# An int4 attention layer whose weights are made during the first two tiles, with PE in place of POOL for peaks and with split Gram matmuls

## The chip, the core and the metric

The kernel runs on one core of a Trainium2 chip. Its engines are PE (TensorE: matmuls, transposes; PEld is its weight load), DVE (VectorE), ACT (ScalarE), POOL (GpSimd) and SP (SyncE, which here only issues DMAs). Each has its own instruction stream; they meet through semaphores. SBUF and PSUM are on-chip memories of 128 partitions; matmul results land in PSUM, in banks of 2 KB per partition. The metric is the device time of one execution in microseconds (us).

## The reference

One post-norm decoder layer over x (16 sequences of 64 tokens, width 512):

```python
x = layernorm(x + attn(x))             # 32 query heads, 8 key/value heads of 128, causal
x = layernorm(x + xattn(x, ctx, ctx))  # linear attention: softmax of q over features, of k over tokens
x = layernorm(x + ffn(x))              # ternary weights
...
def _dequant_matmul(x, qw, scales):
    w = (qw.astype(jnp.float32) - ZERO) * jnp.repeat(scales, GS, axis=0)
    return x @ w
...
q = _apply_rope(q, cos, sin); k = _apply_rope(k, cos, sin)
attn = softmax(where(causal, q @ k^T / sqrt(HD), min)); out = _dequant_matmul(attn @ v, qw_o, scales_o)
...
context = jnp.einsum('bhdn,bhen->bhde', kh, vh)        # the Gram product
out = jnp.einsum('bhde,bhdn->bhen', context, qh)       # then Wo, bo, and a norm over features with g
...
thr = jnp.mean(w_abs) * THRESH_FACTOR                  # bitlinear of gate, up, down
wq = jnp.sign(w) * (w_abs > thr).astype(w.dtype)
```

## The kernel before

The 1024 tokens are 8 **tiles** of 128, the 32 query heads 8 **groups** of 4 that share a key and a value head. A **unit** is the weights of one group g and one contraction block k: 1280 columns (512 of queries, 128 of the key, 128 of the value, 512 of the output projection). It is held as two f16 parts, high and low, so that three f16 matmuls stand for one of higher precision. Four functions run one after the other.

`prepare_block` makes all 32 units. SP loads the integers into the unit's own place; PE spreads the unit's scale row over the partitions (`scale_ps`, L138); DVE computes (integer - 8) x scale into `w32` (L179); ACT writes the high part (L291); POOL writes the low part of three units of a group (L309), DVE of the fourth (L186). Beside it DVE takes the largest |x| of each tile's rows (L192), POOL's `partition_all_reduce` (L314) carries peaks across partitions, the cross stage's weights are split in two f16 parts, and wv and wo are folded into `u`.

`attention_block` has 64 steps, tile by tile, in each tile group by group. Step n holds, on PE in this order: the projection of step n, `pj`, 60 matmuls (L508), and `v_ps`, 12 (L515); the transposes of step n-2's probabilities (L522); the scores of n-1 (L530); the product with v of n-2, `pv` (L539); the output projection of n-3 into `oacc` (L550). On DVE: rope by `by_cos` (L625) and `by_sin` (L628), mask of the scores (L635), `neg_max` (L642), `c_lo` (L647), `rcp` (L657), a share of FFN weight work, and `qk_lo` (L616). On ACT: `qk_hi` (L708), `probs_t` (L712), `c_hi` (L716), the copy of v (L722) and four exponentials (L730). On POOL: `rot` (L742) and the product of the probabilities with `rcp` (L748). A step's `pj` is read by its rope before the next projection may write it. The FFN weight work is in three phases: tiles 0 to 2 sum |w| (L661), two chunks of 512 columns a step; tile 3 makes thresholds and the context's peak (two all-reduces, L753 and L756); tiles 4 to 7 quantise (L598, L603), two chunks in 24 of 32 steps. SP loads chunks into `ffn_in`, two halves. Residual (L679) and LayerNorm (L684 to L692) of a tile follow in the steps after it. Most tiles run in loops.

`cross_block` has eight slots per tile. PE makes key and query logits (L904, L910), transposes (L932, L939), `gm`, the Gram product of context and exponentials (L923), `m` (L949) and `attend` (L893); DVE takes maxima and sums (L984 to L1005), ACT the exponentials. `ffn_block` is not touched.

## Time and profile before

| what | us |
|---|---|
| median of 3 runs | 1146.48 (1144.38 to 1146.68) |
| the profiled execution | 1146.67, its span 1144.90 |
| `prepare_block`, to the first projection | 118.70 |
| `attention_block`, to the first operation of the next | 568.50 |
| `cross_block` | 278.20 |
| `ffn_block` | 179.50 |
| PE, DVE, ACT, POOL busy over the span | 997.5, 811.4, 500.2, 353.3 |

The profile is one execution, seen by the hardware profiler. A row of the timeline gives start and duration of an instruction, its engine, line, operation, what it writes and reads, and in brackets the engine's idle time before it with what ended it. A row that ends in x4 is several in succession. Matmuls overlap, so the distance between starts tells more than the duration.

### The profile page before, as it was taken

Reading aid. Unit: us, or ns where it says so; the run is one execution under the profiler, and the core shown is the slowest. Engines: PE = TensorE matmul, PEld = TensorE weight load, DVE = VectorE, ACT = ScalarE, POOL = GpSimd, SP = SyncE. Lnnn points to the kernel's source line nnn. Section 1 sums busy time; section 2 is a strip of 40 time slices with the busy share of each in tenths; the row PEclk is TensorE's granted clock in tenths of the full one; section 3 lists DMA queues with packets and bytes.
Section 4 is the critical chain, followed back from the end, with each engine's and each line's share of the span. In section 5 each row is a group of like instructions: output and inputs, shape, how many; then the busy total and the mean of one; then the engine's idle time right before and its main releaser. Section 6 shows DMA issues by size and latency. Waiting matters only on the chain. (4 is left out here: it accounts for less than half of the span.)

```text
span 1144.9 us, 25062 instructions
## 1 busy us (share of the span) xinstructions
PE 997.5 (87%) x9098; PEld 655.9 (57%) x9104; DVE 811.4 (71%) x1443; ACT 500.2 (44%) x1274; POOL 353.3 (31%) x298
## 2 busy tenths in 40 slices
PE   3253699999989899999999978999999996999997
PEld 1010677777666677666767745666666663444443
DVE  7686587878747588887888857788898873443434
ACT  2254234343423343334333327777788762430330
POOL 2498222222212232222222224444555441000000
PEclk9999999999999999999999998999999997999999
DMA  9581122222111022231222303121111110000000
GB/s 305 187 316 61 57 93 65 86 73 83 57 52 52 25 86 83 73 111 37 87 78 85 103 29 89 56 66 60 64 28 40 64 43 10 1 1 28 10 1 37
DMA packets 43637, 82.41 MB, mean 72 GB/s; under 512 B 5712, under 2 KB 14288, under 8 KB 43568
## 3 DMA queue, kind: packets, MB, share of 16 engines
q1 hardware_dynamic: 41904, 80.22, 21.1%
q10 hardware_dynamic: 1664, 1.28, 0.4%
q8 instruction: 42, 0.69, 0.3%
q14 instruction: 27, 0.22, 0.1%
HBM read 70.99 MB, written 10.49 MB: 71 GB/s over the span
## 5 line engine op out<-in xcount | busy, mean ns | idle before, releaser
L508 PE MATMUL pj<-keep_xt_hi,keep_weights 128*128 128x128 f16 x2560 | 224.5, 221 | 28.9 <-PEq L70 16.9
L508 PEld LDWEIGHTS pj<-keep_xt_hi,keep_weights 128*128 128x128 f16 x2560 | 200.6, 99 | 46.3 <-issue 26.3
L508 PE MATMUL pj<-keep_xt_lo,keep_weights 128*128 128x128 f16 x1280 | 220.6, 221 | 0.0
L742 POOL TENSOR_TENSOR rot<-by_cos,by_sin 128x640 f32<-128x640 f32 x64 | 98.6, 1541 | 316.1 <-DVE by_sin L628 302.4
L550 PE MATMUL oacc<-keep_weights,c_hi 128*128 128x512 f16 x512 | 156.3, 388 | 1.6 <-DVE keep_x_out L679 1.6
L508 PEld LDWEIGHTS pj<-keep_xt_lo,keep_weights 128*128 128x128 f16 x1280 | 126.3, 99 | 0.0
L730 ACT ACTIVATE probs<-probs,neg_max 128x64 f32<-128x64 f32 x256 | 85.8, 336 | 83.6 <-DVE neg_max L642 83.5
L628 DVE TENSOR_TENSOR by_sin<-pj,keep_sin 64x640 f32<-64x640 f32 x128 | 105.2, 822 | 1.7
L712 ACT ACTIVATE probs_t<-tr 128x256 f32<-128x256 f32 x64 | 24.5, 383 | 178.9 <-PE tr L522 178.9
L1141 POOL TENSOR_TENSOR p_q<-p_q,q_rcp 128x512 f32<-128x512 f32 x64 | 66.8, 1044 | 105.5 <-DVE q_rcp L988 101.9
L550 PE MATMUL oacc<-keep_weights,c_lo 128*128 128x512 f16 x256 | 98.5, 385 | 0.0
L138 PE MATMUL scale_ps<-parts,pick 128*128 128x512 bf16 (+1 forms) x96 | 39.5, 554 | 60.6 <-DVE w L179 41.9
L550 PEld LDWEIGHTS oacc<-keep_weights,c_hi 128*128 128x128 f16 x512 | 45.6, 99 | 70.8 <-issue 26.7
L309 POOL TENSOR_TENSOR keep_weights<-w,keep_weights 128x1280 f32 (+1 forms) x24 | 70.8, 2975 | 23.4 <-ACT keep_weights L291 13.1
L625 DVE TENSOR_TENSOR by_cos<-pj,keep_cos 128x640 f32<-128x640 f32 x64 | 52.5, 821 | 34.3 <-PE pj L508 34.1
L616 DVE TENSOR_TENSOR qk_lo<-rot,qk_hi 128x640 f16<-128x640 f32 x64 | 54.2, 847 | 24.2 <-ACT qk_hi L708 24.2
L923 PE MATMUL gm<-e_t,c_t 128*64 128x128 f32 x512 | 69.5, 279 | 0.9 <-ACT e_t L1095 0.4
L923 PEld LDWEIGHTS gm<-e_t,c_t 128*64 128x64 f32 x512 | 54.2, 136 | 27.8 <-issue 25.3
L1083 ACT ACTIVATE e_k<-kl,k_bias,keep_xfac 128x512 f32<-128x512 f32 x64 | 49.9, 780 | 36.4 <-DVE k_bias L992 31.3
L984 DVE TENSOR_REDUCE k_neg<-kl 128x1 f32<-128x512 f32 x64 | 44.0, 687 | 29.7 <-PE kl L904 28.8
L716 ACT ACTIVATE c_hi<-pv 128x512 f16<-128x512 f32 x64 | 38.2, 597 | 61.0 <-PE pv L539 61.0
L748 POOL TENSOR_TENSOR probs<-probs,rcp 128x256 f32<-128x256 f32 x64 | 41.5, 649 | 72.0 <-DVE rcp L657 72.0
(180 smaller groups left out, 2276.1 us busy)
## 6 DMA issues: line engine op xcount, KB each, us to landing
ffn_in<-in_ffn_w SPq DMA_DIRECT2D x96, 256.0 KB, 3.0
keep_weights<-in_w_int SPq DMA_DIRECT2D x32, 640.0 KB, 5.7
ternary_scratch<-q_out SPq DMA_DIRECT2D x48, 128.0 KB, 1.7
keep_ffn_q<-ternary_scratch SPq DMA_DIRECT2D x24, 256.0 KB, 4.1
x_res<-in_x_rows SPq DMA_DIRECT2D x8, 256.0 KB, 3.5
x_scratch<-keep_x_out SPq DMA_DIRECT2D x8, 256.0 KB, 2.0
ffn_in<-in_c_rows SPq DMA_DIRECT2D x8, 256.0 KB, 2.8
keep_x_raw<-x_scratch SPq DMA_DIRECT2D x8, 256.0 KB, 3.7
```

What stands on the lines that cost most here:

```text
L309: nc.gpsimd.tensor_tensor(weights[:, g, k, 1, :], w32[:, k, :], weights[:, g, k, 0, :], ALU.subtract).then_inc(lo_pool, 1)
L508: last = nc.tensor.matmul(pj[:, cols], w[:, g, k, cols], xs[:, k * P:(k + 1) * P], start=(k == 0 and part == 0), stop=(k == KT - 1 and par ...
L550: last = nc.tensor.matmul(oacc[:], cs[:, (g - 3) % 2, cols], w[:, go, h, PC:WC], start=(go == 0 and h == 0 and part == 0), stop=(go == GRO ...
L616: nc.vector.tensor_tensor(qk_lo[:], rot[:], qk_hi[:], ALU.subtract).then_inc(qk_split, 1)
L625: nc.vector.tensor_tensor(by_cos[:].rearrange("p (h t) -> p h t", h=heads), src, cos[:, None, :].to_broadcast([P, heads, P]), ALU.mult)
L628: last = nc.vector.tensor_tensor(out[a:a + HALF], src[b:b + HALF], sin[b:b + HALF, None, :].to_broadcast([HALF, heads, P]), ALU.mult)
L730: last = nc.scalar.activation(probs[:, cols], probs[:, cols], ACT.Exp, bias=neg_max[:, h:h + 1], accum_out=psum_row[:, h:h + 1])
L742: nc.gpsimd.tensor_tensor(rot[:].rearrange("p (b h q) -> p h b q", b=2, h=GH + 1), by_cos[:].rearrange("p (h b q) -> p h b q", h=GH + 1, b=2),
L923: last = nc.tensor.matmul(gm[:, tk * P:(tk + 1) * P], c_t[:, bk, j * XD:(j + 1) * XD], e_t[:, bk, j, tk * P:(tk + 1) * P], start=(j == 0), ...
L984: nc.vector.tensor_reduce(k_neg[:], kl[:], AX.X, ALU.max, negate=True).then_inc(m["k_maxed"], 1)
L1083: nc.scalar.activation(e_k[:, s % 2, :], kl[:], ACT.Exp, bias=k_bias[:], scale=k_scale, accum_out=z_k[:, b, t:t + 1]).then_inc(m["k_exped" ...
L1141: nc.gpsimd.tensor_tensor(p3, p3, q_rcp[:, :, None].to_broadcast([P, XH, XD]), ALU.mult).then_inc(m["q_normed"], 1)
```

## The change

1. `prepare_block` makes group 0's four units only. All of x (2 MB) is loaded at once into the landing place of the last group, and DVE takes its maximum in one operation. Peaks go across partitions by PE: a transpose, a maximum, a product with a diagonal, a matmul with ones. The columns of two tiles are split at its end. The loads of groups 1 to 6 are queued at once.
2. `attention_block`'s steps 0 to 15 alternate between tiles 0 and 1, group by group. The other 28 units are made in steps -1 to 12, six pieces a step, each of 512, 512 and 256 columns per unit, through a ring of four buffers: PE spreads, DVE multiplies, ACT writes the high, POOL the low part.
3. The order of a step is new: on PE the key head and v come first, spreads stand between the query heads, and `pv` is last; `oacc` has two banks. The sums of |w| are three chunks a step in steps 16 to 31, the context's maxima four a step in 32 and 33, and the quantising 48 chunks over steps 34 to 63 (18 steps with two, 12 with one). The split of the cross stage's weights moves to steps 60 and 61. Everything is unrolled.
4. `cross_block`: the Gram product is computed in two column halves, context blocks j = 0, 1 into PSUM partitions 0 to 63 and j = 2, 3 into 64 to 127, alternating; `m` then contracts over 128 rows. wv and wo are loaded by ACT at its start and folded at slot 1.

```diff
+        x_all = weights[:, GROUPS - 1].rearrange("p k r c -> p (k r c)").bitcast(F32)[:, 0:TOK * D // P]
...
+            sp.dma_start(x_all, ins["x_rows"].rearrange("(p t) d -> p (t d)", p=P)).then_inc(x_in, 16)
...
+                sp.dma_start(landing(0, k), w_int[0, k]).then_inc(w_in[k], 16)
+            for g in range(1, GROUPS - 1):
+                for k in range(KT):
+                    sp.dma_start(landing(g, k), w_int[g, k]).then_inc(keep["group_in"][g], 16)
+            sp.wait_ge(peaked, 2)
...
+            def across(values, count):
+                a, b = values.start, values.stop
+                pe.wait_ge(peaked, count)
+                nc.tensor.transpose(turn_ps[0:b - a, 0:P], peak[:, values], ident[:]).then_inc(turned, 1)
+                pe.wait_ge(diag_done, count)
+                nc.tensor.matmul(spread_ps[:, values], ones[0:b - a, :], diag[0:b - a, 0:b - a],
+                                 start=True, stop=True).then_inc(all_peaked, 1)
...
+            dve.wait_ge(x_in, 16)
+            chain(nc.vector.tensor_reduce(peak[:, 4:5], x_all, AX.X, ALU.max, apply_absolute_value=True))
+            nc.vector.tensor_scalar(peak[:, 4:5], peak[:, 4:5], TINY, None, ALU.max).then_inc(peaked, 1)
+            across(slice(4, 5), 2)
...
+    FIRST = 2 * GROUPS
+    CUTS = ((0, 512), (512, 1024), (1024, WC))
+    UNIT0 = KT
+    PIECES = (GROUPS * KT - UNIT0) * len(CUTS)
+    RING = 4
+    PER_STEP = 2 * len(CUTS)
+    def pieces_of(n):
+        return [j for j in range((n + 1) * PER_STEP, (n + 2) * PER_STEP) if j < PIECES]
+    def piece(j):
+        unit, cut = UNIT0 + j // len(CUTS), j % len(CUTS)
+        return unit // KT, unit % KT, cut, CUTS[cut]
+    def chunks_of(n):
+        if SUM_FROM <= n < CONTEXT_FROM:
+            a = (n - SUM_FROM) * SUM_PER
+            return [(a + r, "sum", a + r) for r in range(SUM_PER)]
+        if CONTEXT_FROM <= n < QUANT_FROM:
+            a = (n - CONTEXT_FROM) * CONTEXT_PER
+            return [(SUMS + a + r, "context", a + r) for r in range(CONTEXT_PER)]
+        if QUANT_FROM <= n < STEPS:
+            upto = lambda m: m * QUANTS // (STEPS - QUANT_FROM)
+            return [(SUMS + TILES + r, "quantise", r) for r in range(upto(n - QUANT_FROM), upto(n - QUANT_FROM + 1))]
+        return []
...
+    residual_at = {residual_step(t): t for t in range(TILES)}
+    split_at = {split_step(t): t for t in range(2, TILES)}
...
+            def spread_piece(j):
+                g, k, cut, (a, b) = piece(j)
+                reached(pe, scaled, j - 1)
+                part, at = (parts[0], a) if cut < 2 else (parts[1], 0)
+                nc.tensor.matmul(scale_ps[j % 2][:, 0:b - a],
+                                 pick[:, g * KT + k:g * KT + k + 1].to_broadcast([P, P]),
+                                 part[:, at:at + b - a], start=True, stop=True).then_inc(spread, 1)
+            def project(n):
+                t, g = tile_of(n), group_of(n)
+                late = pieces_of(n - 1)[2:]
+                hi, lo = xt_hi[:, t % 2, :], xt_lo[:, t % 2, :]
+                if t >= 2 and g == 0:
+                    pe.wait_ge(xt_split, t - 1)
...
+                reached(pe, roped, n)
...
-                if live(n, 2, STEPS):
-                    pe.wait_ge(pt_copied, n - 1)
-                    reached(pe, c_lo_done, n - 2)
-                    gv = (g - 2) % NV
-                    for b in range(2):
-                        rows = slice(b * S, (b + 1) * S)
-                        last = nc.tensor.matmul(pv[:, b, 0:GH * S], v_rows[rows, gv, :], probs_t[rows, :],
-                                                start=True, stop=True)
-                    last.then_inc(weighed, 1)
+                for j in pieces_of(n)[:2]:
+                    spread_piece(j)
...
+                m = n - 2
+                if 0 <= m < STEPS:
+                    pe.wait_ge(pt_copied, m + 1)
+                    pe.wait_ge(v_copied, m + 1)
+                    if m + 1 < FIRST:
+                        pe.wait_ge(masked, m + 2)
+                    reached(pe, c_lo_done, m)
+                    for b in range(2):
+                        rows = slice(b * S, (b + 1) * S)
+                        last = nc.tensor.matmul(pv[:, b, 0:HS], v_rows[rows, m % NV, :], probs_t[rows, :],
+                                                start=True, stop=True)
+                    last.then_inc(weighed, 1)
...
+            def make(j):
+                g, k, cut, (a, b) = piece(j)
+                dve.wait_ge(keep["group_in"][g], 16 * KT)
+                dve.wait_ge(spread, j + 1)
+                reached(dve, lo_done, j - RING + 1)
+                integers = weights[:, g, k].rearrange("p r c -> p (r c)").bitcast(I32)
+                nc.vector.scalar_tensor_tensor(out=ring[j % RING][:, 0:b - a], in0=integers[:, a:b], scalar=-8.0,
+                                               in1=scale_ps[j % 2][:, 0:b - a], op0=ALU.add, op1=ALU.mult
+                                               ).then_inc(scaled, 1)
...
+                few(n)
+                for j in made[0:2]:
+                    make(j)
+                for c in chunks[0:1]:
+                    chunk(*c)
...
+                for j in made[2:3]:
+                    make(j)
...
+                for j in made[3:4]:
+                    make(j)
+                if n < STEPS:
+                    dve.wait_ge(qk_hi_done, n + 1)
+                    reached(dve, scored, n)
+                    nc.vector.tensor_tensor(qk_lo[:], rot[:], qk_hi[:], ALU.subtract).then_inc(qk_split, 1)
+                for j in made[4:]:
+                    make(j)
+                for c in chunks[1:]:
+                    chunk(*c)
...
+            def low(j):
+                g, k, cut, (a, b) = piece(j)
+                pool.wait_ge(hi_done, j + 1)
+                if cut < len(CUTS) - 1:
+                    pool.wait_ge(scaled, j + 2)
+                nc.gpsimd.tensor_tensor(weights[:, g, k, 1, a:b], ring[j % RING][:, 0:b - a],
+                                        weights[:, g, k, 0, a:b], ALU.subtract).then_inc(lo_done, 1)
...
+                if isinstance(n, int) and n == 1:
+                    pe.wait_ge(m["fold_in"], 32)
+                    for h in range(XH):
+                        cols = slice(h * XD, (h + 1) * XD)
+                        for half in range(2):
+                            last = nc.tensor.matmul(nb[half * XD:(half + 1) * XD, cols], wv[:, cols], wo[:, cols],
+                                                    start=True, stop=True)
+                    last.then_inc(m["folded"], 1)
...
                         reached(pe, m["g_copied"], seq)
-                    for j in range(NT):
-                        last = nc.tensor.matmul(gm[:, tk * P:(tk + 1) * P], c_t[:, bk, j * XD:(j + 1) * XD],
-                                                e_t[:, bk, j, tk * P:(tk + 1) * P],
-                                                start=(j == 0), stop=(j == NT - 1))
+                    for r in range(NT // 2):
+                        for half in range(2):
+                            j = half * (NT // 2) + r
+                            last = nc.tensor.matmul(gm[half * XD:(half + 1) * XD, tk * P:(tk + 1) * P],
+                                                    c_t[:, bk, j * XD:(j + 1) * XD],
+                                                    e_t[:, bk, j, tk * P:(tk + 1) * P],
...
+            act.dma_start(wv[:], ins["wv"]).then_inc(m["fold_in"], 16)
+            act.dma_start(wo[:], ins["wo"]).then_inc(m["fold_in"], 16)
             scale_context(0)
```

PE, the end of a step, in the kernel before: last scores matmuls, `pv`, first matmuls of the output projection.

```order
L530 MATMUL scores_ps<-qk_lo,qk_hi 128x64
L530 MATMUL scores_ps<-qk_hi,qk_lo 128x64
L539 MATMUL pv<-probs_t,v_rows 128x256 x2
L550 MATMUL oacc<-keep_weights,c_hi 128x512 x2
L550 MATMUL oacc<-keep_weights,c_lo 128x512
```

The same place after, in a step with pieces; `keep_x_raw` holds the scale rows, `spare` receives the spread scales, and the scores have moved to the tile named `pv`.

```order
L531 MATMUL pv<-qk_lo,qk_hi 128x64
L531 MATMUL pv<-qk_hi,qk_lo 128x64
L453 MATMUL spare<-keep_x_raw,keep_pick 128x512 x2
L545 MATMUL oacc<-keep_weights,c_hi 128x512 x2
L545 MATMUL oacc<-keep_weights,c_lo 128x512
```

The end of the same step, behind two more such pairs, and the first rows of the next step:

```order
L545 MATMUL oacc<-keep_weights,c_hi 128x512 x2
L545 MATMUL oacc<-keep_weights,c_lo 128x512
L558 MATMUL pv<-probs_t,v_rows 128x256 x2
L471 MATMUL pj<-keep_xt_hi,keep_weights 128x128 x2
L471 MATMUL pj<-keep_xt_lo,keep_weights 128x128
```

Two spreads stand between scores and output projection, and the product with v has moved from ahead of the output projection to behind it.

DVE, one step of tiles 0 to 2 before, from rope to `qk_lo`:

```order
L625 TENSOR_TENSOR by_cos<-pj,keep_cos 128x640
L628 TENSOR_TENSOR by_sin<-pj,keep_sin 64x640 x2
L635 SCALAR_TENSOR_TENSOR probs<-scores_ps,keep_fac,keep_mask 128x256
L642 TENSOR_REDUCE neg_max<-probs 128x4
L647 TENSOR_TENSOR c_lo<-pv,c_hi 128x2x4x64
L657 RECIPROCAL rcp<-psum_row 128x4
L660 ISA
L661 ISA
L661 TENSOR_REDUCE abs_sums<-ffn_in 128x1
L616 TENSOR_TENSOR qk_lo<-rot,qk_hi 128x640
```

One step with pieces after, from the mask to the next step's rope; `q_out`, `keep_x_out` and `ffn_in` are the ring's buffers here, `keep_weights` the integers.

```order
L664 SCALAR_TENSOR_TENSOR probs<-pv,keep_fac,keep_mask 128x256
L671 TENSOR_REDUCE neg_max<-probs 128x4
L570 SCALAR_TENSOR_TENSOR q_out<-keep_weights,spare 128x512
L570 SCALAR_TENSOR_TENSOR keep_x_out<-keep_weights,spare 128x512
L681 RECIPROCAL rcp<-psum_row 128x4
L570 SCALAR_TENSOR_TENSOR ffn_in<-keep_weights,spare 128x256
L688 TENSOR_TENSOR c_lo<-pv,c_hi 128x2x4x64
L570 SCALAR_TENSOR_TENSOR ffn_in<-keep_weights,spare 128x512
L698 TENSOR_TENSOR qk_lo<-rot,qk_hi 128x640
L570 SCALAR_TENSOR_TENSOR q_out<-keep_weights,spare 128x512
L570 SCALAR_TENSOR_TENSOR keep_x_out<-keep_weights,spare 128x256
L653 TENSOR_TENSOR by_cos<-pj,keep_cos 128x640
```

Six products stand between the maximum and the next rope, two of them behind `qk_lo`; the sums are gone from these steps, and `rcp` now stands ahead of `c_lo`.

## Rows read from the trace of the kernel before

**Rows 1.** Windows by stage: us, busy by engine (instructions), PE clock, DMA share, GB/s.

```profile
0.00:118.70 118.70, 41.35 (x112) 11.16 (x112) 86.34 (x92) 42.65 (x34) 72.17 (x31) 1.00 0.60 209
118.70:687.20 568.50, 525.19 (x6528) 394.98 (x6528) 433.49 (x727) 210.13 (x776) 145.41 (x138) 0.98 0.22 71
```

**Rows 2.** Timeline of the preparation: DVE's first products, PE's first projection.

```profile
19.84 5.79 DVE L179 SCALAR_TENSOR_TENSOR w<-keep_weights,scale_ps 128x1280 f32<-128x1280 int32 x4 [0.70 <-PE scale_ps L138]
...
119.03 0.42 PE L508 MATMUL pj<-keep_xt_hi,keep_weights 128*128 128x128 f16 x2
...
119.35 0.42 PE L508 MATMUL pj<-keep_xt_hi,keep_weights 128*128 128x128 f16 x2
```

**Rows 3.** Groups by line and shape, 0 to 118.7: count, busy, mean ns, idle before.

```profile
L309 POOL TENSOR_TENSOR keep_weights<-w,keep_weights 128x1280 f32 x21 | 63.0, 3027 | 10.3 <-issue 10.1
...
L186 DVE TENSOR_TENSOR keep_weights<-w,keep_weights 128x1280 f32 x6 | 11.1, 1843 | 0.0
...
L192 DVE TENSOR_REDUCE row_peaks<-keep_x_raw 128x512 f32 x3 | 2.0, 673 | 0.0
...
L219 DVE TENSOR_TENSOR w<-w,parts 128x1280 f32<-128x1280 f32 x1 | 1.5, 1494 | 0.0
```

**Rows 4.** Timeline of DVE: the starts of steps 0, 16, 32 and 63.

```profile
123.96 0.82 DVE L625 TENSOR_TENSOR by_cos<-pj,keep_cos 128x640 f32<-128x640 f32 x1 [5.73 <-PE pj L508]
...
249.68 0.82 DVE L625 TENSOR_TENSOR by_cos<-pj,keep_cos 128x640 f32<-128x640 f32 x1 [0.75 <-PE pj L508]
...
398.87 0.82 DVE L625 TENSOR_TENSOR by_cos<-pj,keep_cos 128x640 f32<-128x640 f32 x1 [1.44 <-PE pj L508]
...
664.36 0.82 DVE L625 TENSOR_TENSOR by_cos<-pj,keep_cos 128x640 f32<-128x640 f32 x1
```

**Rows 5.** Timeline of PE: one quiet step, from `v_ps` to the next `v_ps`.

```profile
167.52 0.28 PE L515 MATMUL v_ps<-keep_weights,keep_xt_hi 128*128 128x128 f16 x2
...
169.69 0.61 PE L550 MATMUL oacc<-keep_weights,c_hi 128*128 128x512 f16 x2
...
172.29 0.28 PE L508 MATMUL pj<-keep_xt_hi,keep_weights 128*128 128x128 f16 x2
...
175.64 0.28 PE L515 MATMUL v_ps<-keep_weights,keep_xt_hi 128*128 128x128 f16 x2
```

**Rows 6.** Timeline of DVE and ACT in step 32, which quantises.

```profile
401.11 0.60 ACT L716 ACTIVATE c_hi<-pv 128x512 f16<-128x512 f32 x1 [0.88 <-PE pv L539]
...
402.37 0.35 ACT L730 ACTIVATE probs<-probs,neg_max 128x64 f32<-128x64 f32 x1 [0.50 <-DVE neg_max L642]
...
403.71 0.72 ACT L708 ACTIVATE qk_hi<-rot 128x640 f16<-128x640 f32 x1
...
405.38 0.81 DVE L616 TENSOR_TENSOR qk_lo<-rot,qk_hi 128x640 f16<-128x640 f32 x1
406.11 0.47 DVE L598 TENSOR_SCALAR below<-ffn_in,thr 128x512 bf16<-128x512 f32 x1
...
407.29 0.82 DVE L625 TENSOR_TENSOR by_cos<-pj,keep_cos 128x640 f32<-128x640 f32 x1
```

**Rows 7.** Timeline of POOL in tile 3, behind an all-reduce.

```profile
337.92 1.52 POOL L742 TENSOR_TENSOR rot<-by_cos,by_sin 128x640 f32<-128x640 f32 x1 [6.89 <-issue]
```

**Rows 8.** Windows of 8 us: behind that stall, and at the start of attention.

```profile
342.80:350.80 8.00, 8.00 (x67) 4.66 (x66) 6.56 (x11) 2.83 (x11) 2.15 (x2) 0.70 0.23 70
...
118.70:126.70 8.00, 6.02 (x76) 5.88 (x77) 2.68 (x4) 0.28 (x1) 0.12 (x1) 1.00 0.21 68
```

**Rows 9.** DMA issues on the page: count, KB each, median us to landing.

```profile
ffn_in<-in_c_rows SPq DMA_DIRECT2D x8, 256.0 KB, 2.8
```

**Rows 10.** Windows of one cross tile: all engines; line L923; line L893 (PE, PEld).

```profile
812.30:844.63 32.33, 31.65 (x211) 20.91 (x209) 26.73 (x64) 24.81 (x49) 16.34 (x15) 1.00 0.17 57
...
812.30:844.63 32.33, 8.67 (x67) 6.77 (x65) 1.00 0.17 57
...
812.30:844.63 32.33, 3.65 (x16) 1.05 (x16) 1.00 0.17 57
```

More of the change, by code:

```diff
@@ L82, in prepare_block @@
[L82 to L89 removed]
+        xt_second = keep["x1_out"]
@@ L136, in unit @@
+            pe.wait_ge(ident_in, 16)
+            across(slice(0, 4), 1)
+            pe.wait_ge(sc_ready, 1)
+            for k in range(KT):
+                if k > 1:
+                    pe.wait_ge(scaled, k - 1)
+                column = pick[:, k:k + 1].to_broadcast([P, P])
                 for a in range(0, WC, 512):
@@ L243, in _ @@
-            dve.wait_ge(small_in, 7 * 16)
-            chain(nc.vector.tensor_scalar(keep["g8"][:], keep["g8"][:], float(XD) ** 0.5, None, ALU.mult))
-            dve.wait_ge(folded, 1)
-            chain(nc.vector.tensor_scalar(keep["u"][:], u_ps[:], float(XD) ** -0.5, None, ALU.mult))
-            with dve.Fori(1, PAIRS) as q:
-                for half in range(2):
-                    group(q, half)
-            dve.wait_ge(row_peaked, TILES)
-            chain(nc.vector.tensor_reduce(peak[:, 6:7], row_peaks[:], AX.X, ALU.max))
@@ L518, in step @@
-                if live(n, 2, STEPS):
-                    pe.wait_ge(normed, n - 1)
-                    reached(pe, pt_copied, n - 2)
+                    return last
+                head(QC)
+                for k in range(KT):
+                    for part, (xs, w) in enumerate(((hi, w_hi), (hi, w_lo), (lo, w_hi))):
+                        last = nc.tensor.matmul(pj[:, QK:PC], xs[:, k * P:(k + 1) * P], w[:, g, k, QK:PC],
+                                                start=(k == 0 and part == 0), stop=(k == KT - 1 and part == 2))
@@ new lines, in project, with few @@
+                last.then_inc(v_projected, 1)
+                if late:
+                    spread_piece(late[0])
+                for h in range(GH):
+                    last = head(h * HD)
+                    if h == GH - 1:
+                        last.then_inc(projected, 1)
+                    if late and h > 0:
+                        spread_piece(late[h])
+            def few(n):
+                if n == CONTEXT_FROM + 1:
+                    pe.wait_ge(summed, 1)
+                    nc.tensor.matmul(few_ps[:, 0:3], ones[:], asum[:], start=True, stop=True).then_inc(all_summed, 1)
+                if n == QUANT_FROM:
+                    pe.wait_ge(peaked, 1)
+                    nc.tensor.transpose(few_ps[0:3, 0:P], peaks[:], ident[:]).then_inc(peaks_turned, 1)
+                if n == QUANT_FROM + 1:
+                    pe.wait_ge(diag_done, 1)
+                    nc.tensor.matmul(few_ps[:, 0:3], ones[0:3, :], diag[:], start=True, stop=True
+                                     ).then_inc(peaks_spread, 1)
@@ new lines, in _ @@
+            for j in pieces_of(-1)[:2]:
+                spread_piece(j)
+            for n in range(ENGINE_STEPS):
+                if n < STEPS:
+                    project(n)
+                m = n - 2
+                if 0 <= m < STEPS:
+                    pe.wait_ge(normed, m + 1)
+                    if m < FIRST:
+                        reached(pe, c_lo_done, m)
+                    else:
+                        pe.wait_ge(pt_copied, m)
+                    if m == FIRST:
+                        pe.wait_ge(scaled, PIECES)
@@ L620, in step @@
+            for j in pieces_of(-1):
+                make(j)
+            for n in range(ENGINE_STEPS):
+                made, chunks = pieces_of(n), chunks_of(n)
+                if n < STEPS:
                     dve.wait_ge(projected, n + 1)
+                    dve.wait_ge(v_copied, n + 1)
                     reached(dve, rotated, n)
@@ new lines, in _ @@
+            for j in pieces_of(-1):
+                high(j)
+            copy_v(0)
+            for n in range(ENGINE_STEPS):
+                made = pieces_of(n)
+                m = n - 2
+                if 0 <= m < STEPS:
+                    act.wait_ge(p_turned, m + 1)
+                    reached(act, weighed, m)
+                    nc.scalar.activation(probs_t[:], turned_ps(m), ACT.Copy).then_inc(pt_copied, 1)
+                m = n - 1
+                if 0 <= m < STEPS:
+                    act.wait_ge(maxed, m + 1)
+                    reached(act, inverted, m)
```

806 lines of the change are left out of this document (377 added, 429 removed).

## The prediction

> **What bounds the kernel now.** I read the stages first [rows 1]. Preparation takes 118.70 us of the profiled execution's span and uses PE for 41 of them; attention takes 568.50 and uses PE for 525; the rest is 457.7, of which FFN (179.5) isn't touched. So attention is bound by PE almost everywhere, and preparation by something else. Its rows name it [rows 2, 3]: the first four weight units were multiplied by 19.84 + 5.79 = 25.6 us; the low parts on POOL then cost 3.03 us each, three in a group, 3 x 3.03 = 9.1 us per group, and before its 21 of them in the loop POOL was idle for only 10.3 in all. The last seven groups are a POOL queue of seven times that.
>
> Next the attention steps, by the starts of `by_cos` in steps 0, 16, 32 and 63 [rows 4]: 125.72 us for steps 0 to 15, 149.19 for 16 to 31, 265.49 for the 31 steps from there. A quiet step, between two `v_ps` rows, is 175.64 - 167.52 = 8.12 us, all PE; its last part, twelve matmuls of 512 columns into `oacc`, takes 172.29 - 169.69 = 2.60, so 0.217 each [rows 5]. In a quantising step another chain is as long [rows 6]: rope start to first exponential 402.37 - 398.87 = 3.50, exponentials 1.34 (to 403.71), `qk_hi` 0.72, `qk_lo` 0.73 (405.38 to 406.11), a chunk 1.18 (to 407.29), where the next rope starts. Steps 24 to 30 hold stalls: POOL starts `rot` only after 6.89 idle that nothing in the profile explains, in the step of an all-reduce [rows 7], and PE falls to a granted clock of 0.70 behind it, though busy for 8.00 of 8.00 [rows 8]. By step starts they are worth about 18 us.
>
> **Preparation.** Removed are 28 of 32 units; kept are the spreads and four products, which ended at 25.6. Peaks by PE take the place of one POOL operation: four short hops instead of one, 0 to 2 us, taken as 0.9, so 26.5. A maximum over 4096 columns of x follows: by the 0.673 for 512 [rows 3] 5.4, by the 1.494 for 1280 columns (L219) 4.8; taken as 5.0, to 31.5. Spreading that peak 1.5 (an estimate between 1 and 2), two low parts on DVE 2 x 1.49 = 3.0 (L219's subtraction; L186's mean 1.84 is beside POOL), two `xt_lo` 1.5 (as `qk_lo`'s 0.73 each), factors and the end of the block 2: project(0) starts at 39.5, against 118.7: **79.2 gained**. The first project is longer. Cold, three matmuls take 119.35 - 119.03 = 0.32 [rows 2], warm 0.17; v now stands ahead of the query heads and spreads lie between them: 7.1 instead of 5.2, so rope(0) at **46.6** instead of 123.96. The loads that feed this are the 2 MB of x and four units, ordered first; group loads for 1 to 6 stand behind them in the same queue.
>
> **Steps 0 to 15, where the units go.** A piece step has two units in six pieces. PE: 8.12 plus spreads of 4 x 0.217 + 2 x 0.11 = 1.09, so 9.2. POOL: two units 6.06, `rot` 1.52, the softmax product about 0.6: 8.2, plus six more waits. DVE: its attention work plus six products, 2 x 1.45 by row 19.84 and something for cutting them. The chain through all three: 3.50 to the first exponential, 1.34, then ACT's `high`, `c_hi`, `high` (each 512 columns as `c_hi`'s 0.60, in flow 0.55) 1.65, `qk_hi` 0.72, 0.15 of hops, `qk_lo` 0.73, a wait of about 0.6 for POOL (ring buffers are returned by `low`), then two products of 0.65 and 0.45: 9.75. I take **9.8**; bounds are PE alone, 9.2, and 12, at which DVE and POOL no longer overlap. Behind a waiting product on DVE stands the next rope, and behind that PE's next project, so this wait counts in full. Step 0 lacks transposes and `pv`: 7.9; step 1, 8.8; eleven at 9.8; the three with no pieces left 8.0. Sum 148.5 against 125.7: **22.8 lost**, rope(16) at 195.1.
>
> **Steps 16 to 31.** With three |w| chunks, of which two lie behind `qk_lo` in part, 6.9 + 2 x 0.6 = 8.1 by the chain, as much as PE. 16 x 8.1 = 129.6; residual and norm of three tiles, each three or four passes of 0.6 to 0.75, 7.2; splits 1.4; a few chunk loads behind stores on SP 4: 142 against 149.2. **7.2 gained**: the POOL stalls (18) are gone with their all-reduces, and chunks take most of it back.
>
> **Steps 32 to 63.** Two steps take four context maxima each through two buffers; a load lands 2.8 us after issue [rows 9], so the third and fourth wait: 11.3 each, bounds 8.3 and 14. Of the 30 others 18 have two quantise chunks and 12 one. The first lies under the exponentials, the second behind `qk_lo`: 3.50 + 1.34 + 0.60 + 0.72 + 0.73 + 1.18 = 8.1, as PE has. With 5.8 for four tiles' residuals and norms, 29 x 8.1 + 5.8 + 22.6 = 263.3 against 265.5: **2.2 gained**, bounds 0 and 15.
>
> **Around the cross stage.** `pv` is now last in a step, so the last tile's chain is longer: 2 lost. Two more DMA issues on ACT ahead of `scale_context` and the fold at slot 1: 2.2 lost, nothing else hides them there. Gram: per tile the 64 matmuls of L923 take 8.67 us, attend's (L893), with as many columns to stream but column halves side by side, 3.65 [rows 10]. Halves alternating could give 8.67 - 3.65 = 5.0 per tile, 40 in all. But DVE is busy for 26.73 of a tile's 32.33 us, and in slots with much on DVE and ACT the time saved becomes a wait for `e_t` or logits. I take 2.0 per tile: **16 gained**, bounds 0 and 38. That halves do run side by side rests on L893's row; PE doesn't show it for L923's f32 with 64 weight columns.
>
> **Sum**: 77.4 - 22.8 + 7.2 + 2.2 - 2 - 2.2 + 16 = 75.8. From the execution's own 1146.67 that is 1070.9; the median before is 1146.48, the same within 0.02%. Forecast **1071**.
>
> **Rivals.** A: Gram halves give nothing, DVE and ACT being the bound of every slot: 1071 + 16 = 1087. For it, 26.73 of 32.33; against it, PE's 31.65 of 32.33 in the same window. The Trainium skill, TensorEngine Tiling (Array Packing), section PSUM Bottleneck, says that tiling speeds the matmuls but not the reading of their results, which may become the bound; by that rule this case would end as A. The row agrees in part: DVE is near, PE nearer.
>
> B: in piece steps POOL and DVE hold each other up: 11.5 instead of 9.8, 11 x 1.7 = 19 more, 1090. For it, L186's subtraction at 1.84 beside POOL, 1.49 without, and the 8.2 that POOL needs of 9.8. Against it, only `qk_lo` on DVE reads two SBUF tiles; the products read `scale_ps` from PSUM. The Trainium skill, SBUF — State Buffer, section Who interferes with whom, states that a VectorE instruction with two SBUF inputs and a GpSimd instruction that reads SBUF exclude each other; rows 3 agree, and by that rule one low part of about 1.2 in front of `qk_lo` would make B of the forecast.
>
> C: steps run at PE's pace and Gram gives 30. 11 x 0.6 + 5.8 + 14 = 26 better: 1045.
>
> D, **slower**: in the 13 piece steps PE pauses a little each step, loses its clock to the lower of its two levels (1.2 instead of 2.4 GHz), and then is the bound with up to twice 9.2. 13 x (18.4 - 9.8) = 112 more: 1183. It decides against the change from 76 / 13 = 5.8 per step on, 15.6 a step. For it, the 0.70 behind the stall [rows 8]; against it, the window 118.70 to 126.70, PE busy for only 6.02 of 8.00 and still at 1.00.
>
> **How the numbers follow.** Forecast 0.56, A 0.17, B 0.13, C 0.09, D 0.05. The range runs from a little under C, 1040 (with preparation 3 and context steps 4 cheaper than taken), to A and B together, 1106; it leaves out D and some of the rest. A measurement here can tell about 0.2% (2.3 us) from no change. Only D ends slower: faster 0.94, same 0.01, slower 0.05.
>
> **What would show it.** In the profile after: first `by_cos` at 45 to 49; step starts 9.8 apart in steps 2 to 12, with DVE's products or POOL's low parts as last releasers; no POOL idle of several us at `rot` in steps 24 to 30, granted clock near 1.00; 8.1 to 8.4 in steps 34 to 63; L923's successor near 4 us per tile, the tile at about 30.3. The forecast is wrong if piece steps are over 11 or under 9.2, if the first rope is after 55 (x loaded late), or if the cross stage stays at 32.3 a tile or falls under 29.

## The result and the profile after

The changed kernel takes 1082.51 us (median of 4 runs, 1081.61 to 1084.66) against 1146.58; the ratio of the runs is 0.9447, its 95% interval 0.9428 to 0.9466. 64 us are gained, 5.5%; 1071 was forecast, in a range of 1040 to 1106. The profiled execution has a span of 1082.9 us.

The stages of the kernel after, as windows (columns as in [rows 1]):

```profile
0.00:47.70 47.70, 6.72 (x18) 2.45 (x18) 28.67 (x44) 8.95 (x9) 5.39 (x6) 1.00 0.98 382
47.70:635.80 588.10, 547.39 (x6617) 399.19 (x6617) 491.86 (x820) 241.90 (x858) 228.74 (x220) 0.98 0.25 80
635.80:904.20 268.40, 232.49 (x1696) 142.42 (x1696) 217.98 (x498) 199.17 (x392) 130.78 (x120) 0.96 0.18 56
904.20:1082.90 178.70, 171.52 (x800) 79.94 (x800) 76.37 (x127) 47.74 (x73) 4.87 (x9) 0.98 0.03 12
```

Preparation gave 71.0 us, attention took 19.6 more, the cross stage 9.8 less. The step starts on DVE's timeline answer to [rows 4]:

```profile
56.23 0.82 DVE L653 TENSOR_TENSOR by_cos<-pj,keep_cos 128x640 f32<-128x640 f32 x1 [0.72 <-ACT v_rows L745]
...
210.62 0.82 DVE L653 TENSOR_TENSOR by_cos<-pj,keep_cos 128x640 f32<-128x640 f32 x1 [1.24 <-PE pj L471]
...
349.48 0.81 DVE L653 TENSOR_TENSOR by_cos<-pj,keep_cos 128x640 f32<-128x640 f32 x1
...
609.40 0.82 DVE L653 TENSOR_TENSOR by_cos<-pj,keep_cos 128x640 f32<-128x640 f32 x1
```

By them the sum of the prediction can be set against the measurement, term by term (us):

| term | forecast | measured | against the forecast |
|---|---|---|---|
| start of the first rope | 46.6 | 56.23 | 9.6 late |
| steps 0 to 15 | 148.5 | 154.4 | 5.9 longer |
| steps 16 to 31 | 142 | 138.9 | 3.1 shorter |
| steps 32 to 62 | 263.3 | 259.9 | 3.4 shorter |
| rope 63 to the first `k_neg`, lost | 4.2 | 31.41 - 26.63 = 4.8 | 0.6 longer |
| first `k_neg` to the end, gained | 16 | 453.87 - 442.06 = 11.8 | 4.2 less |

The differences make 13.8, the distance from the 1069.1 forecast for the span to 1082.9. The largest is at the very start. SP, DVE and PE in the preparation of the kernel after, on the timeline:

```profile
2.11 0.42 SPq L98 DMA_DIRECT2D keep_weights<-in_w_int  x1
...
4.69 35.55 SPq L104 DMA_DIRECT2D keep_weights<-in_w_int  x24
...
20.76 5.79 DVE L183 SCALAR_TENSOR_TENSOR w<-keep_weights,scale_ps 128x1280 f32<-128x1280 int32 x4 [1.45 <-PE scale_ps L129]
...
26.46 4.41 DVE L187 TENSOR_REDUCE peak<-keep_weights 128x1 f32<-128x4096 f32 x1
...
38.49 0.15 DVE L209 TENSOR_SCALAR keep_g<-keep_g 128x1 f32<-128x1 f32 x1
...
40.28 7.07 SPq L107 DMA_DIRECT2D keep_weights<-in_w_int  x4
...
47.79 0.58 PE L453 MATMUL spare<-keep_x_raw,keep_pick 128*128 128x512 bf16 x1 [15.12 <-PEq L66]
```

DVE is through at 38.6, about as forecast. A single issue of a unit takes SP 0.42, but its 24 issues for groups 1 to 6 last 35.55 us, and the four for group 7 behind them end at 47.35; PE starts attention at 47.79. The DMA engines were busy for 0.98 of that stage. So it looks as if the issuing engine itself is held up and the block ends with it; e1 tests this.

A step with pieces, on the timelines of DVE and, for one row, POOL:

```profile
126.82 0.81 DVE L653 TENSOR_TENSOR by_cos<-pj,keep_cos 128x640 f32<-128x640 f32 x1
...
131.77 0.18 DVE L681 RECIPROCAL rcp<-psum_row 128x4 f32<-128x4 f32 x1 [0.31 <-ACT probs L763]
132.42 0.42 DVE L570 SCALAR_TENSOR_TENSOR q_out<-keep_weights,spare 128x256 f32<-128x256 int32 x1 [0.47 <-PE spare L453]
132.77 0.69 DVE L688 TENSOR_TENSOR c_lo<-pv,c_hi 128x512 f16<-128x512 f32 x1
133.98 0.69 DVE L570 SCALAR_TENSOR_TENSOR keep_x_out<-keep_weights,spare 128x512 f32<-128x512 int32 x1 [0.52 <-PE spare L453]
...
134.02 1.16 POOL L798 TENSOR_TENSOR keep_weights<-ffn_in,keep_weights 128x512 f16<-128x512 f32 x1
...
134.58 1.28 DVE L698 TENSOR_TENSOR qk_lo<-rot,qk_hi 128x640 f16<-128x640 f32 x1
...
136.72 0.81 DVE L653 TENSOR_TENSOR by_cos<-pj,keep_cos 128x640 f32<-128x640 f32 x1
```

136.72 - 126.82 = 9.90, and steps 3 to 12 are all 9.90 or 9.91. DVE has three waits, 0.31 for the exponentials and 0.47 and 0.52 for spreads that stand late in PE's projection, and `qk_lo`, which lies beside a low part on POOL, takes 1.28 instead of the 0.81 of [rows 6]. Steps 0 to 2 are 9.66, 10.53 and 10.77. Windows of steps 0 to 3:

```profile
56.23:65.89 9.66, 7.04 (x89) 6.39 (x89) 6.44 (x11) 3.40 (x7) 6.37 (x8) 0.82 0.81 324
65.89:76.42 10.53, 7.93 (x93) 6.75 (x92) 7.93 (x14) 5.13 (x17) 7.88 (x9) 0.84 0.01 2
76.42:87.19 10.77, 8.15 (x97) 6.64 (x96) 8.08 (x15) 6.00 (x19) 7.92 (x9) 0.84 0.01 2
87.19:97.10 9.91, 9.53 (x109) 6.59 (x108) 8.52 (x15) 5.89 (x19) 8.49 (x9) 1.00 0.01 2
```

In each of the first three steps PE stands still once, for 2.83 us (for the first rope), 2.32 (for low parts) and 2.62 (for the mask), and the granted clock of these stretches is 0.82 to 0.84; from step 3 on it is 1.00.

A cross tile after, and its Gram product (L999), answer to [rows 10]:

```profile
790.52:821.59 31.07, 28.20 (x211) 17.39 (x210) 27.16 (x64) 24.71 (x49) 16.34 (x15) 1.00 0.18 59
...
790.52:821.59 31.07, 5.26 (x64) 3.36 (x64) 1.00 0.18 59
```

PE's 64 matmuls take 5.26 instead of 8.67; the tile is shorter by 1.26 us, not 3.41. Where the rest went is in PE's waits of that tile (in total, times, longest):

```profile
PE trp L1016 <- ACT p_t L1157: 1.6, 2, 0.8
PE kl L970 <- ACT e_k L1165: 1.2, 3, 0.6
```

In both, PE waits until ACT has read earlier results out of the tile in PSUM that PE writes next (`p_t` reads `trp`, `e_k` reads `kl`). In the tile before the change the same two waits are 0.3 and 0.2. PE's waits grew by 2.3 us, and 2.15 of the saving were lost.

### The profile page after: what moved, and what is told of

Read it like the earlier page. It is cut to its first block and busy times, and to the rows that moved or that the text cites. A ratio compares the mean times of both kernels' runs of the same rounds, so it can differ in the third digit from the quotient of the medians.

```text
span 1082.9 us, 24456 instructions
## 1 busy us (share of the span) xinstructions
PE 958.1 (88%) x9131; PEld 624.0 (58%) x9131; DVE 814.9 (75%) x1489; ACT 497.8 (46%) x1332; POOL 369.8 (34%) x355
## 5 line engine op out<-in xcount | busy, mean ns | idle before, releaser
L471 PE MATMUL pj<-keep_xt_hi,keep_weights 128*128 128x128 f16 x2560 | 235.7, 221 | 19.2 <-DVE by_sin L656 15.9
L471 PE MATMUL pj<-keep_xt_lo,keep_weights 128*128 128x128 f16 x1280 | 225.8, 221 | 0.0
L817 POOL TENSOR_TENSOR probs<-probs,rcp 128x256 f32<-128x256 f32 x64 | 39.3, 614 | 66.2 <-DVE rcp L681 66.2
L1439 POOL TENSOR_TENSOR frstd<-fveps,keep_neg_half 128x1 f32<-128x1 f32 x8 | 4.5, 557 | 164.2 <-DVE fveps L1393 164.2
L688 DVE TENSOR_TENSOR c_lo<-pv,c_hi 128x512 f16<-128x512 f32 x64 | 44.2, 691 | 19.2 <-ACT c_hi L772 19.1
L698 DVE TENSOR_TENSOR qk_lo<-rot,qk_hi 128x640 f16<-128x640 f32 x64 | 57.9, 905 | 0.0
L798 POOL TENSOR_TENSOR keep_weights<-ffn_in,keep_weights 128x512 f16<-128x512 f32 (+1 forms) x42 | 44.6, 1068 | 34.1 <-ACT keep_weights L739 28.4
L1376 DVE SCALAR_TENSOR_TENSOR h<-up_ps,keep_up_s,silu 128x512 f32<-128x512 f32 x32 | 24.0, 750 | 38.9 <-PE up_ps L1316 34.3
L478 PE MATMUL pj<-keep_weights,keep_xt_hi 128*128 128x128 f16 x512 | 52.5, 226 | 0.0
L558 PE MATMUL pv<-probs_t,v_rows 64*128 64x256 f32 x256 | 45.5, 431 | 5.5 <-DVE probs L664 3.6
## 6 DMA issues: line engine op xcount, KB each, us to landing
keep_weights<-in_x_rows SPq DMA_DIRECT2D x1, 2048.0 KB, 11.2
```

Source lines behind the costliest of these rows:

```text
L471: last = nc.tensor.matmul(pj[:, at:at + HD], w[:, g, k, at:at + HD], xs[:, k * P:(k + 1) * P], start=(k == 0 and part == 0), stop=(k == KT ...
L478: last = nc.tensor.matmul(pj[:, QK:PC], xs[:, k * P:(k + 1) * P], w[:, g, k, QK:PC], start=(k == 0 and part == 0), stop=(k == KT - 1 and p ...
L558: last = nc.tensor.matmul(pv[:, b, 0:HS], v_rows[rows, m % NV, :], probs_t[rows, :], start=True, stop=True)
L698: nc.vector.tensor_tensor(qk_lo[:], rot[:], qk_hi[:], ALU.subtract).then_inc(qk_split, 1)
```

## Experiments

The theory after this reading: (1) SP's issues hold the preparation's end; (2) a piece step is carried by DVE, with PE's late spreads and POOL's collision as its waits; (3) Gram's halves give what DVE and ACT leave of them; (4) the all-reduces were the stalls of steps 24 to 30. Each run differs from the changed kernel (1082.51) by the named edits alone. The kernel before took 1144.22 us beside e1 to e4, 1145.34 beside e5 to e8 and 1144.82 beside e9 and e10, against 1146.58 beside the changed kernel, and the profiled execution of the changed kernel, 1084.66, is 2.1 above its median. So a difference of some 2 us between medians shows nothing by itself, and the readings go by step starts within the profiles. e3, e4, e6, e7 and e8 are single runs.

**e1: the loads of groups 3 to 7 issued in the attention block.** SP's part of the preparation ends with group 2; the second hunk is SP's start in the attention block.

```diff
-            for g in range(1, GROUPS - 1):
+            for g in range(1, 3):
...
+            for g in range(3, GROUPS):
+                for k in range(KT):
+                    sp.dma_start(weights[:, g, k].rearrange("p r c -> p (r c)").bitcast(I32), w_int[g, k]
+                                 ).then_inc(keep["group_in"][g], 16)
```

> The loads of groups 3 to 7 are issued at the start of the attention block instead of in the preparation. Theory: the changed kernel's preparation ends at 47.7 only because SP is held in the issue of the 24 and 4 group loads (24 issues take 35.55 us, the last one ends at 47.34) and the block ends when SP is through; DVE had ended at 38.6. Then the attention block starts at about 39.3, the first rope comes at 47 to 48 instead of 56.23, and the total falls by 8 to 9 us to about 1074. Rival: the DMA engines, busy for 0.98 of these 48 us, are the limit, so weights for the first steps come as late as before: first rope earlier, but steps 1 to 5 longer by the same amount, total within 2 us of 1082.5.

Measured: 1073.7 (1071.17 to 1075.99), ratio to before 0.938 (0.9346 to 0.9414). On its timeline:

```profile
39.51 1.01 PE L454 MATMUL spare<-keep_x_raw,keep_pick 128*128 128x512 bf16 x2 [6.51 <-PEq L66]
...
47.29 0.82 DVE L654 TENSOR_TENSOR by_cos<-pj,keep_cos 128x640 f32<-128x640 f32 x1 [0.73 <-ACT v_rows L746]
```

Attention starts 8.3 us earlier, the rope 8.9, the total is 8.8 less (7.7 by the ratios to the kernel before). Steps 0 to 15 take 155.6, hardly more than 154.4: the weights were not late. The theory holds; the rival that DMA bandwidth is the limit falls.

The first steps of e1, and step 2 of e8 (whose edit lies in later steps), also tell what the granted clock costs. Step 1 of e1 and step 2 of e8:

```profile
58.15:67.58 9.43, 6.50 (x93) 5.18 (x92) 7.83 (x15) 5.44 (x17) 8.21 (x8) 1.00 1.02 414
...
75.95:88.23 12.28, 9.66 (x97) 8.15 (x96) 8.02 (x16) 6.11 (x19) 7.90 (x9) 0.72 0.01 2
```

PE's long wait is the same as in the changed kernel, 2.32 us in step 1 and 2.62 in step 2. Step 1 takes 9.43 at a granted clock of 1.00, and 10.53 at 0.84; step 2 takes 12.28 at 0.72, and 10.77 at 0.84. So 1.1 us of step 1 is the clock and not the wait.

**e2: Gram product in one piece again.**

```diff
+                    for j in range(NT):
+                        last = nc.tensor.matmul(gm[0:XD, tk * P:(tk + 1) * P], c_t[:, bk, j * XD:(j + 1) * XD],
+                                                e_t[:, bk, j, tk * P:(tk + 1) * P],
+                                                start=(j == 0), stop=(j == NT - 1))
```

> The Gram product is put back to one accumulation per 128 columns over 64 partitions; the product m contracts over 64 rows again, all else is as in the changed kernel. Theory (PE's saving of 8.67 - 5.26 = 3.4 us per tile is taken back in part, since DVE and ACT are the next bound): a cross tile takes 32.3 instead of 31.07, total 10 to 12 us more, about 1093. Rival A (the halves give nothing, the cross stage gained by something else): the tile stays at 31.1, total within 2 us of 1082.5. Rival C (all of PE's saving counted): 34.5 a tile, 27 us more.

Measured: 1095.9 (1095.41 to 1096.8), 13.4 more. A tile's window and that of its Gram product:

```profile
795.83:828.16 32.33, 31.65 (x211) 20.92 (x210) 26.72 (x63) 24.82 (x49) 16.32 (x15) 1.00 0.18 57
...
795.83:828.16 32.33, 8.67 (x67) 6.77 (x66) 1.00 0.18 57
```

The tile takes 32.33 and its Gram product 8.67, both as before the change. PE's two waits for ACT are back at what they were:

```profile
PE trp L1013 <- ACT p_t L1154: 0.3, 1, 0.3
PE kl L970 <- ACT e_k L1162: 0.2, 1, 0.2
```

From the first `k_neg` to the end the two profiles differ by 453.75 - 442.06 = 11.7, within the 10 to 12 that theory gave; ahead of it, where nothing was edited, they are equal within 0.3. The rest of the 13.4 is between executions, not of the edit. A and C both fall: the halves give 1.26 of 3.41 per tile.

**e3 and e4: what carries a piece step.** e3 issues each spread's matmul twice (first hunk), e4 shrinks the low part on POOL (second).

```diff
+                for r in range(2):
+                    last = nc.tensor.matmul(scale_ps[j % 2][:, 0:b - a],
...
+                nc.gpsimd.tensor_tensor(weights[:, g, k, 1, a:a + 8], ring[j % RING][:, 0:8],
+                                        weights[:, g, k, 0, a:a + 8], ALU.subtract).then_inc(lo_done, 1)
```

> Each of the 84 spreads in the attention steps is issued twice, with the same result, 1.1 us more of PE work in a piece step. Theory (PE sets the piece step's 9.90: 9.5 of it is busy): piece steps of 10.8 to 11.0, 13 to 15 us more in all. Rival (the chain through DVE, ACT and POOL sets it, PE has 0.4 to 0.8 of slack): 10.2 to 10.5, 4 to 8 us more.

> Left out: all but 8 columns of each piece's low part, so that POOL has nearly nothing of the weights to do (about 5 us less in a piece step) and holds up nobody. Theory (PE and DVE in turn set the piece step; POOL only stretches qk_lo, 1.28 instead of 0.82, and the first steps, where the projection waits for low parts): piece steps 9.3 to 9.6, steps 2 and 3 near 9.9 instead of 10.5 and 10.8, 5 to 9 us less in all. Rival B (POOL, or its collision with DVE, is the bound): 8.8 to 9.2 a step, 10 to 15 us less. If neither POOL nor the collision counts: 9.9 as before.

Measured: e3 1090.23, 7.7 more, of which steps 0 to 15 hold 3.0. Steps 3 to 12 take alternately 10.54 and 9.92, 0.33 more on average for 1.1 us of added PE work, as the rival said; so PE alone isn't the bound, though the spreads count. The long and the short steps differ by 0.15 us in a wait for a spread (0.84 and 0.69), and by who comes first where `qk_lo` meets a subtraction on POOL. The timelines of DVE and POOL in e3, short step and long step:

```profile
128.33 0.84 DVE L700 TENSOR_TENSOR qk_lo<-rot,qk_hi 128x640 f16<-128x640 f32 x1
128.46 1.25 POOL L800 TENSOR_TENSOR keep_weights<-ffn_in,keep_weights 128x256 f16<-128x256 f32 x1
...
138.38 0.67 POOL L800 TENSOR_TENSOR keep_weights<-q_out,keep_weights 128x256 f16<-128x256 f32 x1
138.41 1.32 DVE L700 TENSOR_TENSOR qk_lo<-rot,qk_hi 128x640 f16<-128x640 f32 x1
```

In both steps the two lie side by side, and the one that starts later is the longer one: POOL's takes 1.25 instead of 0.67 in the short step, DVE's 1.32 instead of 0.84 in the long one.

e4, which leaves out all but 8 columns of each low part, took 1079.2. That is 3.3 less, short of the 5 to 9 expected, though steps 0 to 15 are 5.2 shorter. Step 1 (the second step) fell to 9.75 as expected, step 2 stayed at 10.91. Steps 3 to 11 take 9.43, and `qk_lo` 0.82:

```profile
133.24 0.82 DVE L698 TENSOR_TENSOR qk_lo<-rot,qk_hi 128x640 f16<-128x640 f32 x1
```

So the collision with POOL is worth 0.47 per step, and the rest of the low parts on POOL costs nothing there. What is left at 9.43 is DVE's work with the two waits for spreads.

**e5: the late spreads one head earlier.**

```diff
                 head(QC)
+                if late:
+                    spread_piece(late[0])
...
-                    if late and h > 0:
-                        spread_piece(late[h])
+                    if late and h < GH - 1:
+                        spread_piece(late[h + 1])
```

> The four spreads inside a projection stand one head earlier each (behind the key head, and behind the first three query heads). Theory (DVE carries the piece step: 8.05 us of work, 0.47 and 0.52 of waiting for these spreads, 0.31 for the exponentials, 0.46 by which qk_lo is longer beside POOL): the two waits shrink, the step falls to 9.2 to 9.45, where PE's own 9.1 is next, total 6 to 9 us less than 1082.5. Rival (PE in its own order is the bound, or the spreads then wait for their two buffers): 9.8 to 9.9 as before, total within 2 us.

Measured: 1077.04 (1076.53 to 1077.84), 5.5 less (4.2 by the ratios to the kernel before), a little under the 6 to 9 expected; steps 0 to 15 are 6.7 shorter, and steps 2 to 12 take 9.47. DVE and, in one row, POOL in such a step:

```profile
128.61 0.42 DVE L570 SCALAR_TENSOR_TENSOR q_out<-keep_weights,spare 128x256 f32<-128x256 int32 x1
129.50 0.69 DVE L688 TENSOR_TENSOR c_lo<-pv,c_hi 128x512 f16<-128x512 f32 x1 [0.47 <-ACT c_hi L772]
130.11 0.68 DVE L570 SCALAR_TENSOR_TENSOR keep_x_out<-keep_weights,spare 128x512 f32<-128x512 int32 x1
130.70 0.82 DVE L698 TENSOR_TENSOR qk_lo<-rot,qk_hi 128x640 f16<-128x640 f32 x1
130.76 1.78 POOL L798 TENSOR_TENSOR keep_weights<-ffn_in,keep_weights 128x512 f16<-128x512 f32 x1
...
132.67 0.42 DVE L570 SCALAR_TENSOR_TENSOR ffn_in<-keep_weights,spare 128x256 f32<-128x256 int32 x1 [0.55 <-POOL keep_weights L798]
```

Both waits for spreads are gone from DVE, and `qk_lo` is short again; in their place stand 0.47 for ACT's `c_hi` and 0.55 for a ring buffer that POOL gives back. The collision has changed sides: `qk_lo` now starts first, and POOL's low part beside it takes 1.78 instead of 1.16. It ends at 132.54, and DVE's product that waits for its buffer starts at 132.67. The saving stops at 0.43 a step because those two waits are next, which is a little short of the 0.45 to 0.7 expected.

**e6: context maxima two a step.**

```diff
-    CONTEXT_PER = TILES // 2
-    QUANT_FROM = CONTEXT_FROM + 2
+    CONTEXT_PER = 2
+    QUANT_FROM = CONTEXT_FROM + TILES // CONTEXT_PER
```

> Context maxima two a step over steps 32 to 35 instead of four a step over 32 and 33; the 48 quantise chunks over 28 steps instead of 30. Theory (steps 32 to 34 are long, 10.93, 11.24 and 9.90, because the third and fourth chunk wait for loads behind two buffers and PE's transposition of the peaks then waits 3.1 us): those steps fall to 8.0 to 8.6, two quantise chunks more in later steps cost 0 to 2, total 5 to 8 us less. Rival (the waits are those of the few operations on peaks, wherever they stand): the long steps move to 36, total within 2 us.

Measured: 1075.38, 7.1 less. Steps 32 to 35 take 7.41, 7.68, 8.07 and 8.84 instead of 10.93, 11.24, 9.90 and 9.06; the later steps take 1.8 us more in all than they did (220.6 against 218.8 from step 36 to 62). The long steps don't move: the loads behind two buffers were the cause of steps 32 and 33, in which DVE had waited 2.25 and 2.14 us for such a load. Step 34 is another matter. Its windows in the changed kernel and in e7, which edits nothing here:

```profile
371.65:381.55 9.90, 9.69 (x103) 6.46 (x103) 7.34 (x14) 2.94 (x11) 2.15 (x2) 0.83 0.02 4
...
370.95:379.16 8.21, 8.00 (x103) 6.04 (x103) 7.35 (x14) 2.70 (x11) 2.16 (x2) 1.00 0.01 2
```

PE's wait for the peaks ends just behind the start of this step and is much the same in both, 3.11 and 2.84 us; what differs is the granted clock behind it. So 1.7 of the 9.1 us that e6 saves in steps 32 to 35 is a clock that some executions keep without this edit.

**e7: pv ahead in the tail alone.**

```diff
+                for part_of in ((output_of, weigh) if n < STEPS else (weigh, output_of)):
+                    part_of(n)
```

> In the steps behind the last projection alone pv stands ahead of the output projection again. Theory (pv being last is what makes the tail longer: from rope 63 to the last residual 22.5 us, before 18.8): 2 to 4 us less. Rival (the tail is the sum of its matmuls at the lower clock, whatever their order): within 1 us.

Measured: 1080.84, 1.7 less, which by itself is within what runs differ by. In its profile, rope 63 to the first `k_neg` takes 28.16 instead of 31.41: 3.3 less, at the only place that was edited. In e1, e2 and e5, which don't edit that place, the stretch is 31.0, so 2.8 to 3.3 is shown.

**e8: POOL's all-reduces back in the attention block, in place of PE's transpose and matmuls.**

```diff
+                if n == CONTEXT_FROM:
+                    pool.wait_ge(summed, 1)
+                    nc.gpsimd.partition_all_reduce(gsum[:], asum[:], P, RADD).then_inc(all_summed, 1)
+                if n == QUANT_FROM:
+                    pool.wait_ge(peaked, 1)
+                    nc.gpsimd.partition_all_reduce(gpeaks[:], peaks[:], P, RMAX).then_inc(peaks_spread, 1)
```

> The two peaks of the attention block are carried across partitions by POOL's all-reduce again, in steps 32 and 34 behind the softmax product; the rest is as changed. Theory (the stalls of the kernel before, 6.89 us of POOL idle ahead of rot and the clock's fall after them, come from the all-reduces): POOL idle of some 7 us ahead of rot twice, and 10 to 18 us more in all, less what steps 32 to 34 hide of it by their own waits. Rival (they came from the loops or from the phase's waits): no such idle time, total within 2 us.

Measured: 1096.86, 14 more, of which steps 32 to 62 hold 11.2. POOL's timeline there:

```profile
361.54 0.43 POOL L808 PARTITION_ALL_REDUCE gsum<-asum  x1 [5.67 <-issue]
368.98 1.52 POOL L794 TENSOR_TENSOR rot<-by_cos,by_sin 128x640 f32<-128x640 f32 x1 [7.01 <-issue]
...
389.78 0.39 POOL L811 PARTITION_ALL_REDUCE gpeaks<-peaks  x1 [5.91 <-issue]
```

The profile gives the operation 0.43, but POOL idles 5.67 ahead of it and 7.01 behind it, as in [rows 7], and steps 33 and 35 take 17.1 us each. So the stalls around the all-reduces came from them. One stall of the kernel before is not covered: step 23 took 11.98, ahead of the first all-reduce at 330.59 us; there PE stands still for 2.28 us with no wait that the profile shows, and the cause stays open.

**e9 and e10: together.** e9 joins e1, e5, e6 and e7; e10 also puts the two loads of the fold behind the first split on ACT:

```diff
+            scale_context(0)
+            split(0, 0)
             act.dma_start(wv[:], ins["wv"]).then_inc(m["fold_in"], 16)
             act.dma_start(wo[:], ins["wo"]).then_inc(m["fold_in"], 16)
-            scale_context(0)
-            split(0, 0)
```

> Late group loads, early spreads, context maxima two a step and pv ahead in the tail, together. The four act at different places (preparation, steps 0 to 12, steps 32 to 35, the steps behind 63), so theory expects their sums: 8.8 + 5.5 + 7.1 + 2 to 3.3 = 23 to 25 less than 1082.5, about 1058 to 1060. Rival (a later wait takes part of it back, most likely the first steps, which have shorter notice of their weights): 1062 to 1067.

> As e9, and the two DMA issues of wv and wo on ACT stand behind the context's scaling and first split instead of ahead of them. Theory (the prediction's, that they stand in full on the path into the cross stage): 1.1 us less than e9, and from the last residual to the scaling 4 us instead of 5.1. Rival (the start waits for SP's loads or something else): the same as e9 within what can be told.

Measured: e9 1060.1 (1059.01 to 1061.97), ratio to before 0.9262 (0.9249 to 0.9274); e10 1057.65 (1056.28 to 1058.61), ratio 0.9235 (0.9223 to 0.9248). The four nearly add up: 22.4 less than the changed kernel (21.2 by the ratios), where 23 to 25 were expected. In e10 the scaling starts 609.65 - 605.63 = 4.02 after the last residual, against 5.16 in e9 and 5.18 in the changed kernel; of the 2.4 us between the medians 1.14 is shown by this, the rest is not assigned. e10 beats both kernels.

## Why the prediction came out as it did

The direction, the range and the main mechanism held, and the sum was 11.5 us too low against the median (and 13.8 against the profiled execution, 1084.66). One of the prediction's own signs of being wrong came true: the first rope is at 56.23, after 55. It named x loaded late as the reason, but DVE's maximum over x at 26.46 follows the products without a wait. The other two signs did not come: piece steps are at 9.90, a cross tile at 31.07. By its steps:

- **Preparation, missed.** "Project(0) starts at 39.5" was right for DVE (38.6), but the sum priced the group loads at nothing because they "stand behind them in the same queue". That is a statement on the transfers, not on the engine that issues them: SP was held in its issues until 47.35, and the block ended with it. That is 47.8 against 39.5, 8.3 of the 9.6 us, and e1 gives it back. The other 1.3 is the first projection, which with its pieces took 8.4 from PE's start instead of 7.1.
- **Piece steps, size right, split off.** 9.8 was forecast, 9.90 measured; that the size came out so near is in part luck. (The chain's terms add up to 9.79, not to the 9.75 written.) The chain was said to pass through ACT's `high` and `qk_hi` with 0.6 for POOL at the ring. In fact DVE carries it: 1.0 of the step is waiting for spreads late in PE's order, which the sum had not, and 0.47 is `qk_lo` beside a low part. e3, e4 and e5 separate these.
- **Steps 0 to 2, missed.** 7.9, 8.8 and 9.8 were taken; they are 9.66, 10.53 and 10.77. That is 4.5 of the 5.9 us. This is rival D's mechanism in small: PE waits 2.3 to 2.8 us once per step, a wait that the sum had not, and its granted clock falls to 0.82 to 0.84 on the mean of a step, between its two levels of 2.4 (1.00) and 1.2 GHz. It did not go on into the other piece steps, where PE is busy for 9.53 of 9.91 and the clock stays at 1.00. In step 1 the clock alone makes 1.1 of the 1.7 us, as e1's step with the same wait shows; step 2 is longer too where the clock is lower (e8). How the excess of steps 0 and 2 divides between clock and wait is not shown.
- **Steps 16 to 63, 6.5 better.** As forecast, the stalls are gone with the all-reduces (e8). Quiet steps are 8.0 rather than 8.1, and most quantising steps without a residual take 6.9 to 8.0. The two context steps took 10.93 and 11.24, near the 11.3 forecast, but step 34 took 9.90 too, at a granted clock of 0.83 behind PE's wait of 3.1 us for the peaks.
- **Tail and start of the cross stage.** 4.2 was forecast, 4.8 measured. The order of `pv` cost 2.8 to 3.3 (e7) instead of 2, the two issues 1.1 (e10) instead of the 2.2 that they and the fold were given. The two misses offset each other, so the near sum is luck.
- **Gram, mechanism right, size off.** Halves do run side by side with 64 columns, 5.26 instead of 8.67 us. The mis-sized term is PE's saving: 5.0 per tile was taken from L893's row, and 3.41 came. The share that is lost to waits was about right, 2.15 of 3.41 against 3.0 of 5.0. So 1.26 per tile reach the time, not 2.0; with the two ends of the stage that is 11.8 (e2 shows 11.7), not 16.

Of the rivals, B's price fails although its mechanism is there. The Trainium skill, SBUF — State Buffer, section Who interferes with whom, has a VectorE instruction with two SBUF inputs exclude a GpSimd instruction that reads SBUF. `qk_lo`, at 1.28 beside a low part and 0.82 without, agrees. But only one operation per step is of that kind, so it costs 0.47, not 1.7. Rival A's price, nothing for the halves, fails too, but its mechanism took more than half of PE's saving. The section PSUM Bottleneck of the Trainium skill's page TensorEngine Tiling (Array Packing) says that tiling speeds the matmuls but not the reading of their results, which may become the bound. The trace agrees in part: PE's waits until ACT has read `trp` and `kl` grew from 0.5 to 2.8 us per tile. The prediction had named DVE and ACT, and waits for `e_t` or logits; both waits of PE that grew end with ACT, whose `e_k` in turn waits 4.1 us in that tile for DVE's `k_bias`.

## What to carry to other kernels

A DMA that is wanted late still costs the engine that issues it, and a block ends only when its slowest issuer is through: leave loads that nobody in the block needs to the next one. When an engine carries a step, look at what it waits for in another engine's fixed order; four matmuls moved by one place gave some 5 us. When matmuls get faster inside a stage where other engines read their results, ask which of those reads PE will wait for next, and count only part of the saving: here 1.26 of 3.41 us.
